# Three routed groups of 16, 12 and 4 heads in place of two groups and four dense heads

**Trace summary.** The page is one execution under the profiler, slowest core; times in us unless marked ns, Lnnn a source line. Parts: engine busy times, 40 slices in busy tenths (PEclk is TensorE's granted clock), DMA queues, the critical chain, the costliest instruction groups (busy, mean ns, idle before and its releaser), DMA issues.

```text
span 674.0 us, 11007 instructions
## 1 busy us (share of the span) xinstructions
PE 633.1 (94%) x3260; PEld 481.7 (71%) x3260; DVE 498.3 (74%) x1079; ACT 336.5 (50%) x877; POOL 199.7 (30%) x188
## 2 busy tenths in 40 slices
PE   4999998998999998699999999999999899999994
PEld 3787786876778776587888787787877666765441
DVE  3899998998999999588788887778884343700147
ACT  4565455554554545356557555545444755653000
POOL 1002164065146228200611034101600477000760
PEclk9999999999999999799999999999999999999998
DMA  7465567347326337644665447444683699875683
GB/s 245 144 181 159 153 184 240 125 140 269 113 88 221 126 115 223 210 132 139 218 188 153 140 140 250 132 121 140 223 246 110 201 367 368 284 265 227 196 279 141
DMA packets 85688, 127.98 MB, mean 190 GB/s; under 512 B 8000, under 2 KB 40384, under 8 KB 85632
## 3 DMA queue, kind: packets, MB, share of 16 engines
q1 hardware_dynamic: 76672, 97.92, 46.0%
q0 software_dynamic: 8960, 29.37, 12.2%
HBM read 79.73 MB, written 47.53 MB: 189 GB/s over the span
## 4 chain that ended last, share of the span: by engine, by line
PE 66%; DVE 16%; DMA 7%; issue 6%; SPq 3%; ACT 0%; DVEq 0%; ACTq 0%
PE y L805 23%; PE h_ps L874 9%; PE o_ps L894 8%; PE xg_ps L855 4%; PE y L946 4%; PE y L919 4%; DVE weighted L1130 4%; DMA weighted<-in_x_turned_dram 3%; PE m_ps L829 3%; DMA xg<-sorted_rows 3%; DVE weighted L1125 2%; DVE weighted L1113 2%; PE xg_ps L805 2%; PE t_ps L779 2%; PE o_ps L805 2%
## 5 line engine op out<-in xcount | busy, mean ns | idle before, releaser
L805 PE MATMUL y<-pair,toep 128*128 128x256 f32 (+1 forms) x904 | 240.2, 407 | 0.5 <-DMA toep<-padded_taps 0.5
L805 PEld LDWEIGHTS y<-pair,toep 128*128 128x128 f32 x904 | 165.1, 193 | 34.9 <-DMA toep<-padded_taps 0.9
L511 POOL TENSOR_TENSOR rstd<-ve,minus_half 128x2 f32<-128x2 f32 (+2 forms) x26 | 26.9, 1035 | 299.8 <-DVE ve L1042 299.7
L874 PEld LDWEIGHTS h_ps<-wa,xg_turned 128*128 128x128 f32 x560 | 71.6, 193 | 30.3 <-issue 28.6
L536 POOL DMA_INDIRECT sorted_rows<-xn,slot_of x56 | 75.5, 1348 | 26.3 <-issue 14.9
L654 ACT COPY xg_turned<-xg_ps 128x512 f32<-128x512 f32 x70 | 41.2, 588 | 73.0 <-PE xg_ps L855 72.3
L874 PE MATMUL h_ps<-wa,xg_turned 128*128 x560 | 76.8, 281 | 0.3 <-ACT xg_turned L654 0.2
L1113 DVE TENSOR_TENSOR weighted<-y,qs 128x320 f32<-128x320 f32 x78 | 38.3, 491 | 49.7 <-PE y L805 49.3
L894 PE MATMUL o_ps<-wb,hidden_turned 128*128 x140 | 72.8, 601 | 0.8 <-ACT hidden_turned L666 0.8
L1130 DVE TENSOR_TENSOR weighted<-weighted 128x768 f32<-128x768 f32 x64 | 61.3, 957 | 10.0 <-issue 6.0
L1125 DVE TENSOR_TENSOR weighted<-weighted 128x768 f32<-128x768 f32 x64 | 61.3, 957 | 1.5 <-ACT weighted L592 1.1
(11 more groups left out here) (146 smaller groups left out, 1036.9 us busy)
## 6 DMA issues: line engine op xcount, KB each, us to landing
xg<-sorted_rows SPq DMA_DIRECT2D x70, 256.0 KB, 3.6
outputs<-yo SPq DMA_DIRECT2D x70, 256.0 KB, 3.3
c_in<-in_c_t_dram SPq DMA_DIRECT2D x32, 352.0 KB, 4.8
x<-in_x_t_dram SPq DMA_DIRECT2D x32, 256.0 KB, 5.1
toep<-padded_taps SPq DMA_DIRECT2D x32, 256.0 KB, 4.3
weighted<-in_x_turned_dram SPq DMA_DIRECT2D x32, 256.0 KB, 3.3
out_dram<-x SPq DMA_DIRECT2D x32, 256.0 KB, 2.8
sorted_rows<-zeros SPq DMA_DIRECT2D x23, 256.0 KB, 4.1
```

Source lines behind the costliest of these rows:

```text
L511: nc.gpsimd.tensor_tensor(out, base, minus_half[:, 0:n], ALU.pow).then_inc(done, 1)
L805: product = pe.matmul(unit_ps[bank_of(no)][:, 0:hi - lo], toep[:, h % 2, (r - n) * P:(r - n + 1) * P], pair[:, h % 2, n, lo:hi], start=(n ...
L874: product = pe.matmul(h_ps[:, 0:RANK], xgt[:, n * P:(n + 1) * P], wa_flat[:, bass.ds(offsets[t] + n * RANK, RANK)], start=(n == 0), stop=( ...
```

**Old kernel.**

| what | before |
|---|---|
| median of 3 runs (range) | 674.99 us (674.26 to 675.51) |
| the profiled execution: time, span | 675.76 us, 674.0 us |
| busy: TensorE, VectorE, ScalarE, GpSimd | 94%, 74%, 50%, 30% |
| mean granted clock of TensorE | 0.991 |
| moved | 127.98 MB, mean 190 GB/s |
| TensorE idle before a tile's transposes (L855), for the tile's load | 7.4 us in all; 5.3 us of it at group 0's opening |
| last TensorE product ends | 665.0 us |
| granted clock at 279 to 283 us, behind that idle time | 0.50 |
| DMA, 540 to 570 us | busy share 1.00 to 1.04, 349 to 397 GB/s |

**Computes.**

```python
kv = einsum("bhil,bhjl->bijhl", c, c)            # products of channel pairs of a head
y  = irfft(rfft(kv, 1024) * rfft(ssm_kernel, 1024))[..., :512] + kv * D
x  = x + einsum("bijhl,bhil->bjhl", y, layernorm(x))
r  = layernorm(x)                                # 4096 rows of 512
p  = softmax(r / norm(r) @ router_w)             # 8 experts, the top 2 of each row, rescaled
x  = x + sum(combine[:, e, None] * (r @ Wa[e] @ Wb[e]) for e in range(8))   # rank 128
```

**Change tried.** The last four heads become a third group of 15 tiles, and the dense path is empty. Regions begin one block later, behind a block of zeros of their own that is written in slots 2 to 12; a tile that is not full now reaches back into zeros instead of forward. So the zero rows no longer depend on the counts. A group's first tile stands at the third position of its slot, not the first. Which slots make a head's own products on VectorE alone is now read from the plan (heads 20 to 31 before and after). The table of each group takes the same twelve steps, and finding the outputs three steps instead of five.

```diff
-WINDOWS = [16, 12]
+WINDOWS = [16, 12, 4]
+ZERO_BLOCKS = [base + e * (n + 1) for base, n in zip(WBASE, WINDOWS) for e in range(E)] + list(range(SPARE, SPARE + E - 1))
...
-                fresh = t if t < NT and opens(window_of_tile(t)) <= s else None
+                fresh = t if t < NT and (opens(window_of_tile(t)), 2) <= (s, p) else None
...
-STEPS_ALL = [("T", DENSE, 0)]
+STEPS_ALL = [("T", DENSE, 0)] if DENSE < H else []
...
-ALONE = opens(0) + 1
+ALONE = [s + 1 for s in range(H - 1) if len([a for kind, a, b in PLAN[s] if kind == "A" and a is not None]) >= 2]
...
-            def clear_rows(win, e):
-                if e == 0:
-                    sp.wait_ge(s_tab, YTAB * win + TAB)
-                    ends[win] = loaded(mybir.EngineType.SP, table[0:1, win % 2, 0:E], ROWS - P)
-                sp.dma_start(sorted_x[bass.ds(ends[win][e], P), :].rearrange("p (n c) -> p n c", n=NB), no_row).then_inc(s_zero, 16)
+            def clear_rows(block):
+                if block == 0:
+                    sp.wait_ge(s_set, 2)
+                at_row = ZERO_BLOCKS[block] * P
+                sp.dma_start(sorted_x[at_row:at_row + P, :].rearrange("p (n c) -> p n c", n=NB), no_row).then_inc(s_zero, 16)
 
             def open_window(win):
...
-                sp.wait_ge(s_zero, 16 * (E - 1 + E * (win + 1)))
+                sp.wait_ge(s_zero, 16 * len(ZERO_BLOCKS))
+                sp.wait_ge(s_tab, YTAB * win + TAB)
...
-                if s == 2:
-                    sp.wait_ge(s_set, 2)
-                    for k in range(E - 1):
-                        sp.dma_start(sorted_x[(SPARE + k) * P:(SPARE + k + 1) * P, :].rearrange("p (n c) -> p n c", n=NB), no_row).then_inc(s_zero, 16)
+                for block in range(3 * (s - 2), 3 * (s - 2) + 3):
+                    if 0 <= block < len(ZERO_BLOCKS):
+                        clear_rows(block)
...
-                    for win in range(NW):
-                        if s == opens(win) - 1 and p < E // 2:
-                            clear_rows(win, 2 * p)
-                            clear_rows(win, 2 * p + 1)
...
-                if s == GATED:
+                if s == GATED and DENSE < H:
                     gates()
...
-        regions = WBASE[i] + np.arange(E) * (n + 1)
+        regions = WBASE[i] + np.arange(E) * (n + 1) + 1
```

More of the change, by code:

```diff
@@ L44 @@
 PLACES = 21
-TAB, YTAB = 13, 18
+TAB, YTAB = 13, 16
 YB = 3
@@ L75 @@
 K_TRIL = K_THR + E * sum(WINDOWS)
-K_JUMP = K_TRIL + E * E
-K_BASE = K_JUMP + NW * E
-K_K = K_BASE + NW * E
+K_K = K_TRIL + (E + 1) * E
 K_ROW = K_K + MAXT
@@ L176 @@
 ALL = plan_all()
-END = max(SLOTS, len(GATHER) + 1, max(s for s, p in ALL) + 1)
+END = max(SLOTS, len(GATHER) + 1, max([s for s, p in ALL], default=0) + 1)
 def ended_all(s):
@@ L201, in steps_at, with turned_before @@
     return PLAN[s] if s < SLOTS else []
-ALONE = opens(0) + 1
+ALONE = [s + 1 for s in range(H - 1) if len([a for kind, a, b in PLAN[s] if kind == "A" and a is not None]) >= 2]
+def turned_before(h):
+    return len([j for j in range(h) if j not in ALONE])
 MOMENTS = {0: [4, 5], 1: [6, 7]} | {s: [s + 6] for s in range(2, H - 6)}
@@ L264, in build @@
         c_row = sb("c_row", [P, L])
+        c_sum = sb("c_sum", [P, NB * CH // 2])
         pair = sb("pair", [P, 2, NB, REC])
@@ L288, in build @@
         scaled, ex = sb("scaled", [P, 2, QUAD]), sb("ex", [P, 2, QUAD])
-        full = sb("full", [P, E * max(E, max(WINDOWS))])
-        of_e, ends_sb = sb("of_e", [P, 4, E]), sb("ends_sb", [P, E])
-        upto = full[:, 0:E * E]
+        full = sb("full", [P, E * max(E + 1, max(WINDOWS))])
+        of_e, ends_sb = sb("of_e", [P, 4, E + 1]), sb("ends_sb", [P, E + 1])
+        upto = full[:, 0:(E + 1) * E]
         passed = sb("passed", [P, MAXT * E])
         of_k = sb("of_k", [P, 2, MAXT])
-        table = sb("table", [1, 2, E + 2 * MAXT], I32)
+        table = sb("table", [1, 2, 2 * MAXT], I32)
         xg = sb("xg", [P, TR, L])
@@ L368, in chunk_of @@
         def chunk_of(kind, win, k, n):
-            lo = E + kind * MAXT + k
+            lo = kind * MAXT + k
             return table[0:1, win % 2, lo:lo + n]
@@ L373, in _ @@
         def _(sp):
-            rows, ends = {}, {}
+            rows = {}
             no_row = zeros[:].unsqueeze(1).to_broadcast([P, NB, P])
@@ L387, in load_c_row @@
                 if h >= 1:
-                    sp.wait_ge(s_cT, h)
+                    sp.wait_ge(s_cT, turned_before(h))
                 sp.dma_start(c_row[:], c_flat[h]).then_inc(s_cr, 16)
@@ L478, in _ @@
                 for p, (kind, a, b) in enumerate(steps_at(s)):
-                    if p == 2 and s + 2 < ALONE:
+                    if p == 2 and s + 2 < H and s + 2 not in ALONE:
                         load_c_row(s + 2)
@@ L557, in _ @@
             nc.gpsimd.memset(rstd1[:, 0:1], 1.0).then_inc(s_set, 1)
-            pool.wait_ge(s_set, 3)
+            nc.gpsimd.memset(ends_sb[:, E:E + 1], float(SPARE * P)).then_inc(s_set, 1)
+            pool.wait_ge(s_set, 4)
             power(shift1[:, 0:1], rstd1[:, 0:1], s_set)
-            pool.wait_ge(s_set, 4)
+            pool.wait_ge(s_set, 5)
             scale1(0, 1, 1)
@@ L771, in turn_c @@
             def turn_c(h):
-                pe.wait_ge(s_cr, 16 * (h + 1))
+                pe.wait_ge(s_cr, 16 * (turned_before(h) + 1))
                 if h >= 3:
@@ L784, in turn_q @@
                 pe.wait_ge(s_qn, h + 1)
-                if h < ALONE:
+                if h not in ALONE:
                     pe.wait_ge(s_d0, h + 1)
@@ L1001, in _ @@
                     convolve(s, 1)
-                if s + 1 < ALONE:
+                if following and s + 1 not in ALONE:
                     turn_c(s + 1)
@@ L1017, in _ @@
                     ranks((s - 5) // QUAD)
-                    convolve(s, 5)
+                    if this:
+                        convolve(s, 5)
                 if back:
@@ L1045, in own_products @@
                 dve.wait_ge(s_c[h % 2], 16 * (h // 2 + 1))
-                dve.wait_ge(s_cT, h + 1)
+                dve.wait_ge(s_cT, turned_before(h) + 1)
                 if h >= 2:
@@ L1054, in own_products_alone @@
                 c, own = c_in[:, h % 2, :, 0:CH], pair[:, h % 2, :, D0:D4]
-                part = got[:, 0, 0:NB * CH // 2].rearrange("p (n c) -> p n c", n=NB)
-                dve.wait_ge(s_own, 5 * (h - ALONE) + k)
+                part = c_sum[:].rearrange("p (n c) -> p n c", n=NB)
+                if 5 * ALONE.index(h) + k:
+                    dve.wait_ge(s_own, 5 * ALONE.index(h) + k)
                 if k == 0:
@@ L1075, in near_products @@
                 c, p = c_in[:, h % 2], pair[:, h % 2]
-                if h == 0 or h >= ALONE:
+                if h == 0 or h in ALONE:
                     dve.wait_ge(s_c[h % 2], 16 * (h // 2 + 1))
@@ L1286, in keep_ends @@
                     dve.wait_ge(s_tab, YTAB * win)
-                nc.vector.tensor_copy(ends_sb[:], m_ps[:, 64:64 + E]).then_inc(s_tab, 1)
+                nc.vector.tensor_copy(ends_sb[:, 0:E], m_ps[:, 64:64 + E]).then_inc(s_tab, 1)
             def make_table(win, k):
@@ L1292, in make_table @@
                 thr = K_THR + E * FIRST[win]
-                ends = ends_sb[:]
+                ends = ends_sb[:, 0:E]
                 out = table[0:1, win % 2]
-                count, upto_e, jump = (of_e[:, i] for i in range(3))
+                count, upto_e, offset, jump = of_e[:, 0, 0:E], of_e[:, 1], of_e[:, 2], of_e[:, 3, 0:E]
                 some = full[:, 0:E * n].rearrange("o (e j) -> o e j", j=n)
@@ L1300, in make_table @@
                 if k == 0:
-                    ins = nc.vector.tensor_copy(out[:, 0:E], ends[0:1])
-                elif k == 1:
                     ins = nc.vector.tensor_tensor(some, ends.unsqueeze(2).to_broadcast([P, E, n]),
                                                   cst[:, thr:thr + E * n].rearrange("o (e j) -> o e j", j=n), ALU.is_gt)
+                elif k == 1:
+                    ins = nc.vector.tensor_reduce(count, some, AX_X, ALU.add)
                 elif k == 2:
-                    ins = nc.vector.tensor_reduce(count, some, AX_X, ALU.add)
+                    ins = nc.vector.tensor_tensor(upto.rearrange("o (a b) -> o a b", b=E), count.unsqueeze(1).to_broadcast([P, E + 1, E]),
+                                                  cst[:, K_TRIL:K_TRIL + (E + 1) * E].rearrange("o (a b) -> o a b", b=E), ALU.mult)
                 elif k == 3:
-                    ins = nc.vector.tensor_tensor(upto.rearrange("o (a b) -> o a b", b=E), count.unsqueeze(1).to_broadcast([P, E, E]),
-                                                  cst[:, K_TRIL:K_TRIL + E * E].rearrange("o (a b) -> o a b", b=E), ALU.mult)
+                    ins = nc.vector.tensor_reduce(upto_e, upto.rearrange("o (a b) -> o a b", b=E), AX_X, ALU.add)
                 elif k == 4:
-                    ins = nc.vector.tensor_reduce(upto_e, upto.rearrange("o (a b) -> o a b", b=E), AX_X, ALU.add)
+                    if win == 0:
```

(51 more changed lines are left out.)

**Estimate beforehand.** TensorE, busy for 94% of the span, was taken as the bound: 665 - 25 - 6 = 634 us for its last work, some 20 us of chain to 654 us, a few for late loads; 657 us predicted, between 646 and 668 us.

**Effect.** The edit cost 0.55% of the run time.

The changed kernel takes 677.43 us (median of 10 runs, 673.56 to 682.29), the kernel before 674.41 us beside it. The ratio is 1.0055, with an interval of 1.0028 to 1.0082: slower by half a per cent. The forecast was 657 us.

A forecast was written before the change was run, and what follows sets the result against it.

The forecast's parts named there:

- the overlap: Tail: TensorE's saving reaches the last product, near 634 us, with only a few microseconds added for late tile loads.
- TensorE gains 25 us: Tail on TensorE: four dense heads removed (57.2 us plus an estimated 3 us), 15 tiles added (35 us).
- The transfers press too, so I add a few microseconds: Tail from 530 us: about 12 MB join 38.34 MB on queues already full at 540 to 570 us; tile loads come late.
- The last four heads end in a chain of some 20 us behind the last product: Kernel's end: last tile's store, eight gathers, landing, sums and last store take some 20 us, where before it was 9 us.
- The opening of group 0 gives back 6 us: Opening of group 0: early zero rows and a first tile two positions later end TensorE's wait, about 6 us back.
- With the zero writes done early: Zero rows moved ahead of group 0's opening, part of the 6 us expected back; no cost was set for them.
- The way to the other side that was named: Tail bound by transfers: 50 MB at 345 GB/s take 146 us, from 522 us, ending at 678 us; slower 0.04.

**Why the prediction was wrong.**

The forecast was 657 us and faster; the change took 677.4 us against 674.4 us and is slower. The main cause is the third routed group itself: with the last four heads put back through all experts, and everything else of the change kept but the zero blocks of that group, the kernel took 669.5 us, so the group costs 7.9 us where 25 us were forecast as gain. It shortens the stretch up to the last product by 8.9 us only, since tiles come 15.7 us late, most of it behind loads that land late in full queues, and it lengthens what stands behind the last product by 14.6 us (23.6 us against 9.0 us).

The step that failed is the overlap: that the saving on TensorE would reach the last product but for a few microseconds of late tile loads. The last product was forecast for 634 us and ended at 651.4 us. Of the other terms, the last chain was 3.6 us longer than forecast, and what the zero rows gave up to the last head's turn was 4.0 us and not 6 us.

- "TensorE gains 25 us": as work, this holds. The wide dense products were 57.2 us, and the step from tile to tile is 2.35 us, so 15 tiles are 35 us; the dense heads' transposes were nearer to 6 than to 3 us, so the saving was some 28 us. But only 8.9 us of it arrive at the last product. The last 45 tiles come 15.7 us late: 8.2 us idle before loads, some 2 us at the lower clock behind the longest of these waits, 1.3 us of new products that rank the last heads' rows, and many small delays. The other 3 us or so go in the last tile, 5.5 us from its start to the last product, whose steps wait for each other with no work left to fill in.
- "The transfers press too, so I add a few microseconds": this term was mis-sized. From 530 us on 50.4 MB are moved, before 38.3 MB; the 12 MB of the forecast were right. The forecast took them for a surcharge on a tail bound by TensorE. From 560 to 600 us the queues instead are full at 399 GB/s on average, and TensorE is busy for 34.8 of the 40 us; with the last four heads put back it was 314 GB/s, and TensorE never stopped. With tile loads that bring a quarter of their rows the kernel took 670.9 us, 6.6 us less. The largest single gap (tiles start at 579.7, 586.2 and 590.7 us) is the tile load behind four head stores on one queue: with those stores behind the last tile load the gap was gone, yet tiles still came 12.0 us late and the kernel took 677.4 us, since the stores then filled the queues to the end. The Trainium skill (DMA: Bandwidth & Descriptors, section on queues, rings and completion order) says that a DMA engine takes the descriptors of one queue in ring order and changes between queues in turns. The trace fits the first half, but shows it only in part: the load behind the stores took 7.95 us to land, the six before it 5.4 to 7.2 us. The larger part of the delay came earlier, since the four issues held SyncE for 3.5 us and the load went out 2.8 us late. The second half was not tried apart.
- "The last four heads end in a chain of some 20 us behind the last product": the mechanism was right, and 23.6 us were measured. The step was written as a term and not as the stage's new limit: with four of the eight last gathers left out, the kernel took 672.2 us, 5.3 us less, while its last tile started only 0.8 us earlier.
- "The opening of group 0 gives back 6 us": right, and a little more. Across it the changed kernel gains 9.5 us, of which 2.35 us are a tile put off to the tail. The first tile's load lands at 277.8 us and its transposes run at 282.1 us.
- "With the zero writes done early": that they would be free was taken without a reason. Written in slots 2 to 12, they hold up the queue on which TensorE's next operand comes; heads 6 to 10 fall from 0.8 us ahead to 6.3 us behind. With the zero rows moved out of slots 2 to 10 the kernel took 674.5 us, 2.9 us less.
- The way to the other side that was named, a tail bound by transfers with the last chain behind it, ending at 678 us, came within a microsecond of the measured time. Its size came from 50 MB at 345 GB/s; the measured mean is 348 GB/s. That the end was met so closely is partly luck: it set some 10 us of chain behind 146 us of transfers, where the transfers run on through a chain of 23.6 us. As a mechanism it is half right: TensorE's gaps and the last chain, which stands behind the last tile with no TensorE work beside it, share the loss.

What stays open: what makes the rest of the 15.7 us. The gap at the head stores is some 6 us; the rest lies in many small delays, up to 1.7 us each, most of them in stretches with full queues. Fewer bytes take part of it away: 10.4 us were left with tile loads that bring a quarter of their rows, 12.4 us with such shorter gathers for most heads of the first group, each in one profiled execution. A fourth load under way (675.9 us) and earlier gathers on GpSimd (678.8 us) brought nothing beyond the scatter.

**What to carry to other kernels.**

When work on one engine is exchanged for less work that goes through memory, the bytes have to be set against the stage's free transfer rate, not against the mean of the run: here 12 MB more met queues that were already full for 30 us. And what closes a kernel should need no round trip through memory: the dense heads were costly on TensorE, but they filled it while the earlier groups were stored, gathered and added, and behind them came only additions and stores, 9.0 us. Early writes that nobody waits for still stand in a queue; put them where no load on the path shares it.

**What the runs showed of the hardware.**

- With full queues the issue itself holds SyncE. A head store's issue took 0.4 us (median) in the kernel before and 1.40 us at 576.6 us in the changed one, at a DMA busy share of 1.04; a zero block's took 3.65 us at 155.86 us, and all that stood behind it on SyncE came later. Where the head stores were held back to the end, the last ones were issued every 0.68 us; at 256 KB each that is 385 GB/s, so SyncE then issued at about the rate of the full queues.
- Zero blocks go in small packets. From 60 to 160 us, where 22 zero blocks were written, the hardware queue moved 23421 packets and 19.11 MB, in the kernel before 12562 packets and 13.93 MB: 10859 packets for 5.18 MB more, 0.48 KB each. They took 6.6 us to land where a tile store of the same 256 KB took 3.8 us (medians over the run, at other times of it).
- Late operands cost more than the wait. TensorE stood still from 582.5 to 586.2 us; the granted clock was 0.50 (the 1.2 GHz level) from 586 to 590 us, and a tile's eight products took 1.71 us in place of 0.94 us. At 168 to 174 us, behind the wait for c_row, it was 0.50 as well.
